# Five blocks of the second feed-forward stage's first GEMM placed inside the last steps of the attention

### What does this kernel compute?

```python
def _L0_attn_ref(x, Wq, Wk, Wv, Wo):
    B, S, _ = x.shape
    q = (x @ Wq.T).reshape(B, S, N_HEADS, HEAD_DIM).transpose(0, 2, 1, 3)
    k = (x @ Wk.T).reshape(B, S, N_HEADS, HEAD_DIM).transpose(0, 2, 1, 3)
    v = (x @ Wv.T).reshape(B, S, N_HEADS, HEAD_DIM).transpose(0, 2, 1, 3)
    q = _apply_rope(q)
    k = _apply_rope(k)
    scores = jnp.einsum('bhqd,bhkd->bhqk', q, k) / np.sqrt(HEAD_DIM).astype(np.float32)
    scores = jnp.where(causal, scores, -jnp.inf)
    attn = jax.nn.softmax(scores, axis=-1)
    out = jnp.einsum('bhqk,bhkd->bhqd', attn, v)
    ...
    return out @ Wo.T

def _L0_ffn_ref(x, w1, b1, w2, b2):
    w1q = _bit_quant(w1)
    w2q = _bit_quant(w2)
    h = jnp.einsum('bsd,fd->bsf', x, w1q) + b1
    h = jax.nn.gelu(h, approximate=False)
    return jnp.einsum('bsf,df->bsd', h, w2q) + b2

x = x + 0.5 * _L0_ffn_ref(_layernorm(x, axis=-1), ...)
x = x + _L0_attn_ref(_layernorm(x, axis=-1), ...)
x = x + 0.5 * _L0_ffn_ref(_layernorm(x, axis=-1), ...)
```

### Which lines change?

The layer norm, transpose and split of the second feed-forward's chunk 0 move from period 15 to period 14 of the attention. Of the 8 blocks of its first GEMM, TensorE does five inside the attention: block 0 in period 15 ahead of `OT(p, 0)`, block 1 in period 15 ahead of `WO`, block 2 in period 16 ahead of `OT(p, 0)`, block 3 behind it, and block 4 ahead of `WO`. They go to banks 0 to 4, and the remaining blocks 5, 6 and 7 to banks 5, 0 and 1. The GELU table is loaded at the end of ScalarE's attention code and no longer at the start of the second feed-forward, and chunk 0 of that stage is written out ahead of the loop. All arithmetic stays.

```diff
--- before.py
+++ after.py
@@ -16,6 +16,7 @@
 HD = D // HEADS
 KC = D // P
 FC = F // P
+AHEAD = 5
 TILES = BATCH * SEQ // P
 CT = 4
 CHUNKS = TILES // CT
@@ -159,6 +160,18 @@
                 nc.vector.tensor_tensor(xt_lo[:, k, :], banks[k][:], xt_hi[:, k, :].bitcast(F32), ALU.subtract)\
                   .then_inc(xt_lo_s, 1)
 
+        def hidden(c, f, to, x=(xt_hi, xt_lo)):
+
+            for i, (k, part) in enumerate((k, part) for part in x for k in range(KC)):
+                last = nc.tensor.matmul(to[:], w1q[:, k, f * P:(f + 1) * P], part[:, k, :], start=i == 0, stop=i == 2 * KC - 1)
+            last.then_inc(h_ready, 1)
+
+        def hidden_ahead(pe, f):
+            if f == 0:
+                pe.wait_ge(xt_hi_s, KC * (CHUNKS + 2))
+                pe.wait_ge(xt_lo_s, KC * (CHUNKS + 2))
+            hidden(CHUNKS, f, banks[f])
+
         def constants(pool):
             for n, (m, value) in enumerate(((ident, 0.0), (minus_half, -0.5), (ones_mean, 1.0 / (D * F)), (ident_b, 0.0),
                                             (mask_qk, 0.0), (mask_kq, 0.0), (pad_cols, 0.0),
@@ -189,6 +202,7 @@
             base = phase * CHUNKS
             norm = phase * (CHUNKS + 1)
             h_bank, y_bank = banks[2:6], banks[6:8]
+            in_turn, from_zero = h_bank + h_bank, banks[0:6] + banks[0:2]
             with nc.sbuf_tensor(f"g{phase}", [P, FC, CN], F32) as g, \
                     nc.sbuf_tensor(f"g_hi{phase}", [P, FC, CN], F32R) as g_hi, \
                     nc.sbuf_tensor(f"g_lo{phase}", [P, FC, CN], F32R) as g_lo, ExitStack() as staging:
@@ -356,8 +370,8 @@
 
                 @block.scalar
                 def _(act):
-                    act.preload_act_table(ACT.Gelu)
                     if phase == 0:
+                        act.preload_act_table(ACT.Gelu)
                         act.sem_inc(g_ready, 4)
                         with nc.allow_non_contiguous_dma(reason="b1 is 4 KiB in all"):
                             act.dma_start(b1c[:], b1.rearrange("(c p) -> p c", p=P)).then_inc(bias_in, 16)
@@ -366,9 +380,10 @@
                     def chunk(c, more):
                         gc = c + base
                         first = phase == 0 and isinstance(c, int) and c == 0
+                        of = from_zero if phase == 1 and isinstance(c, int) and c == 0 else in_turn
                         for f in range(FC):
                             act.wait_ge(h_ready, FC * gc + f + 1)
-                            nc.scalar.activation(g[:, f, :], h_bank[f % 4][:], ACT.Gelu, bias=b1c[:, f:f + 1]).then_inc(g_ready, 1)
+                            nc.scalar.activation(g[:, f, :], of[f][:], ACT.Gelu, bias=b1c[:, f:f + 1]).then_inc(g_ready, 1)
                             if f - 1 in BY_ACT or (first and f > 0):
                                 act.wait_ge(g_ready, 4 + FC * gc + f)
                                 nc.scalar.copy(g_hi[:, f - 1, :], g[:, f - 1, :]).then_inc(ghi_act, 1)
@@ -392,7 +407,9 @@
                         act.wait_ge(attw_in, 80)
                         for hi, _, full, _ in att_weights:
                             nc.scalar.copy(hi[:], full[:]).then_inc(attw_hi, 1)
-                    with act.Fori(1 - phase, LAST) as c:
+                    else:
+                        chunk(0, True)
+                    with act.Fori(1, LAST) as c:
                         chunk(c, True)
                     chunk(LAST, phase == 0)
 
@@ -407,6 +424,8 @@
                         gc = c + base
                         n = c + norm
                         first = phase == 0 and isinstance(c, int) and c == 0
+                        opening = phase == 1 and isinstance(c, int) and c == 0
+                        into = from_zero if opening else in_turn
                         pe.wait_ge(xt_hi_s, KC * n + KC)
                         pe.wait_ge(xt_lo_s, KC * n + KC)
                         for f in range(FC):
@@ -415,11 +434,13 @@
                             if f == FC // 2 and first:
 
                                 pe.wait_ge(s_quant, 2)
-                            pe.wait_ge(g_ready, FC * gc + f + 1)
-                            for i, (k, part) in enumerate((k, part) for part in (xt_hi, xt_lo) for k in range(KC)):
-                                last = nc.tensor.matmul(h_bank[f % 4][:], w1q[:, k, f * P:(f + 1) * P], part[:, k, :],
-                                                        start=i == 0, stop=i == 2 * KC - 1)
-                            last.then_inc(h_ready, 1)
+                            if opening and f < AHEAD:
+                                continue
+                            if opening and f > AHEAD:
+                                pe.wait_ge(g_ready, 4 + FC * gc + f - AHEAD)
+                            elif not opening:
+                                pe.wait_ge(g_ready, FC * gc + f + 1)
+                            hidden(gc, f, into[f])
                         def second(t, f):
                             for part in (g_hi, g_lo):
                                 last = nc.tensor.matmul(y_bank[t % 2][:, 0:D], part[:, f, t * P:(t + 1) * P], w2q[:, f, :],
@@ -450,14 +471,16 @@
 
                         pe.wait_ge(s_quant, 1)
                         chunk(0, True)
-                    with pe.Fori(1 - phase, LAST) as c:
+                    else:
+                        chunk(0, True)
+                    with pe.Fori(1, LAST) as c:
                         chunk(c, True)
                     chunk(LAST, phase == 0)
 
         feed_forward(0)
         attention(nc, sem, banks, scratch, res, (wqk_hi, wqk_lo), (wv_hi, wv_lo), (wo_hi, wo_lo), cos_t, sin_t, ident, ident_b, mask_qk, mask_kq, minus_rows,
                   fence_q, fence_k, pad_cols, stats, normaliser, mean, rstd, xn, xt_hi, xt_lo,
-                  CHUNKS + 1, moments, ln_stats, ln_apply, transpose_x, round_xt, split_xt)
+                  CHUNKS + 1, moments, ln_stats, ln_apply, transpose_x, round_xt, split_xt, hidden_ahead)
         feed_forward(1)
 
 
@@ -508,7 +531,7 @@
 
 def attention(nc, sem, banks, scratch, res, wqk, wv, wo, cos_t, sin_t, ident, ident_b, mask_qk, mask_kq, minus_rows,
               fence_q, fence_k, pad_cols, stats, normaliser, mean, rstd, xn, xt_hi, xt_lo,
-              following, moments, ln_stats, ln_apply, transpose_x, round_xt, split_xt):
+              following, moments, ln_stats, ln_apply, transpose_x, round_xt, split_xt, hidden_ahead):
     s_ring, t_ring, o_bank, mixed = banks[0:3], banks[3:5], banks[5], banks[6:8]
     turn_bank = o_bank
     mt_bank = s_ring[2]
@@ -641,7 +664,7 @@
                         split_max(p, 0)
                     if p.has(3):
                         rotate(p, 0)
-                    if p.known and p.p == BATCH - 1:
+                    if p.known and p.p == BATCH - 2:
                         moments(pool, following)
                 else:
                     if p.has(3):
@@ -849,11 +872,12 @@
                         middle(p, 1)
                 if p.has(1):
                     copy_max(p, h)
-                if p.known and p.p == BATCH - 1 and h == 1:
+                if p.known and p.p == BATCH - 2 and h == 1:
                     round_xt(act, following)
 
             act.preload_act_table(ACT.Exp)
             periods(act.Fori, step)
+            act.preload_act_table(ACT.Gelu)
 
         @block.tensor
         def _(pe):
@@ -1009,9 +1033,18 @@
                         S(p, n)
                     if p.has(0):
                         T(p, n)
+                closing = p.known and p.p == BATCH - 1
+                last = p.known and p.p == BATCH
                 if h == 0:
+                    if closing:
+                        hidden_ahead(pe, 0)
+                    if last:
+                        hidden_ahead(pe, 2)
                     if p.has(-1):
                         OT(p, 0)
+                    if last:
+                        pe.wait_ge(t_done, UNITS * BATCH)
+                        hidden_ahead(pe, 3)
                     if p.has(3):
                         QK(p)
                 else:
@@ -1023,11 +1056,14 @@
                         OT(p, 1)
                     if p.has(4, 2):
                         XT(p)
+                    if closing:
+                        hidden_ahead(pe, 1)
+                    if last:
+                        hidden_ahead(pe, 4)
                     if p.has(-1):
                         WO(p)
-                    if p.known and p.p == BATCH - 1:
+                    if p.known and p.p == BATCH - 2:
                         pe.wait_ge(s_done, UNITS * BATCH)
-                        pe.wait_ge(mt_sb, 2 * BATCH)
                         transpose_x(pe, following)
                 if p.has(1):
                     MT(p, h)
```

### What did one profiled run look like?

The page is one execution under the profiler, slowest core; times in us unless marked ns, Lnnn a source line. Parts: engine busy times, 40 slices in busy tenths (PEclk is TensorE's granted clock), DMA queues, the critical chain, the costliest instruction groups (busy, mean ns, idle before and its releaser), DMA issues. The chain is left out here.

```text
span 627.2 us, 17977 instructions
## 1 busy us (share of the span) xinstructions
PE 572.7 (91%) x6596; PEld 499.9 (80%) x6596; DVE 465.9 (74%) x943; ACT 336.1 (54%) x595; POOL 248.9 (40%) x446
## 2 busy tenths in 40 slices
PE   1899999999468999999999999999986899999997
PEld 1688888888457888888888888887764788888886
DVE  5977777777569788888888797877643577777764
ACT  1764444443315667666667666567554544444442
POOL 5484333432726444543535435433120333433320
PEclk9999999999979999999999999999999799999999
DMA  8430000000486766455666555656300000000001
GB/s 270 136 98 2 0 0 0 0 0 4 124 243 182 198 178 194 141 172 158 197 178 170 153 156 169 188 162 195 106 4 1 1 33 33 33 33 33 33 33 34
DMA packets 71140, 63.42 MB, mean 101 GB/s; under 512 B 4130, under 2 KB 64322, under 8 KB 71106
## 3 DMA queue, kind: packets, MB, share of 16 engines
q1 hardware_dynamic: 69922, 62.81, 34.4%
q10 hardware_dynamic: 1184, 0.14, 0.2%
HBM read 33.03 MB, written 29.36 MB: 99 GB/s over the span
## 5 line engine op out<-in xcount | busy, mean ns | idle before, releaser
L680 DVE TENSOR_REDUCE mx<-bank 128x2 f32<-128x512 f32 (+1 forms) x192 | 118.6, 683 | 41.0 <-PE bank L868 40.9
L425 PE MATMUL bank<-w2q,g_hi 128*128 128x256 f32 x512 | 124.5, 284 | 1.7 <-DVE g_lo L308 1.4
L371 ACT ACTIVATE g<-bank,b1c 128x512 f32<-128x512 f32 x128 | 88.3, 690 | 66.5 <-PE bank L420 63.1
L425 PE MATMUL bank<-w2q,g_lo 128*128 128x256 f32 x512 | 122.5, 280 | 0.0
L797 ACT ACTIVATE probs<-bank 128x512 f32<-128x512 f32 x192 | 111.1, 597 | 9.7 <-PE bank L868 1.7
L425 PEld LDWEIGHTS bank<-w2q,g_hi 128*128 128x128 f32 x512 | 96.5, 188 | 3.3 <-DVE w2q L318 1.3
L425 PEld LDWEIGHTS bank<-w2q,g_lo 128*128 128x128 f32 x512 | 96.4, 188 | 0.7
L308 DVE TENSOR_TENSOR g_lo<-g,g_hi 128x512 fp32r<-128x512 f32 x128 | 83.9, 688 | 3.5
L420 PE MATMUL bank<-xt_hi,w1q 128*128 128x512 f32 x256 | 82.9, 406 | 3.3 <-DVE xt_lo L159 1.8
L420 PE MATMUL bank<-xt_lo,w1q 128*128 128x512 f32 x256 | 82.0, 402 | 0.0
L254 POOL TENSOR_TENSOR res<-res,b2h 128x1024 f32 (+1 forms) x16 | 38.3, 2391 | 98.3 <-DVE xn L139 72.4
(11 more groups left out here) (118 smaller groups left out, 1145.0 us busy)
## 6 DMA issues: line engine op xcount, KB each, us to landing
qk_slots<-parts SPq DMA_DIRECT2D x32, 384.0 KB, 3.7
q<-qk_slots SPq DMA_DIRECT2D x32, 384.0 KB, 4.0
k<-qk_slots SPq DMA_DIRECT2D x32, 384.0 KB, 4.7
qk_slots<-parts SPq DMA_DIRECT2D x32, 256.0 KB, 3.3
res<-x SPq DMA_DIRECT2D x8, 512.0 KB, 3.5
qk_slots<-parts SPq DMA_DIRECT2D x32, 128.0 KB, 3.2
out<-res SPq DMA_DIRECT2D x8, 512.0 KB, 2.9
w1f<-w1t SPq DMA_DIRECT2D x2, 512.0 KB, 6.9
```

The costliest lines, as they stand in the source:

```text
L371: nc.scalar.activation(g[:, f, :], h_bank[f % 4][:], ACT.Gelu, bias=b1c[:, f:f + 1]).then_inc(g_ready, 1)
L425: last = nc.tensor.matmul(y_bank[t % 2][:, 0:D], part[:, f, t * P:(t + 1) * P], w2q[:, f, :], start=f == 0 and part is g_hi, stop=f == FC ...
L680: nc.vector.tensor_reduce(o, i, AX.X, ALU.max).then_inc(s_done, 1)
```

### How long did it take before?

| what | value |
| --- | --- |
| measured time, median of 3 runs (lowest to highest) | 626.81 us (624.5 to 628.22) |
| the profiled execution: its own time / its span | 629.51 us / 627.2 us |
| TensorE (PE) matmuls busy | 572.7 us, 91% of the span |
| VectorE (DVE) busy | 465.9 us, 74% |
| ScalarE (ACT) busy | 336.1 us, 54% |
| GpSimd (POOL) busy | 248.9 us, 40% |
| first feed-forward, attention, second feed-forward | the attention block ends and the second feed-forward begins at about 490.4 us |
| start of the first GEMM of the second feed-forward / of its second GEMM | 490.93 us / 500.50 us |

### What was predicted before the run?

TensorE was taken to bound most of the kernel, chains the seam of the two stages. Terms -3.3 - 1.2 + 0.9 + 0.4 + 2.0 = -1.2 us gave 625.6 us, range 622.8 to 628.4.

### What happened to the run time?

About level: a run takes 0.32% less time than it did.

The changed kernel takes 625.9 us (median of 20 executions, 624.68 to 627.18), the kernel before, in the same comparison, 628.46 us (20 executions, 623.58 to 630.01). The ratio is 0.9968, with a 95% interval of 0.9954 to 0.9982: 2.0 us faster, 1.1 to 2.9 (the medians by themselves lie 2.6 us apart). The profiled execution took 624.68 us, with a span of 622.7 us against 627.2.

What follows compares the result with a forecast made beforehand.

Steps and rivals of the forecast that it cites:

- The chunk would shrink by 3.3 us: First chunk of the second feed-forward: with five blocks ready GELU starts at once and VectorE needs about 9.5 us, minus 3.3.
- Filled waits keep the clock up: Period 16: if filled gaps keep the clock up, WO of batch 15 takes 1.7 instead of 2.9 us, minus 1.2.
- Block 0 costs 0.9 us: Period 15: block 0 stands ahead of a chain TensorE already waits for 0.9 us at its end, plus 0.9 us.
- Blocks 2 and 3 cost 0.4 us: Period 16: blocks 2 and 3 overfill TensorE's waits, plus 0.4 us.
- VectorE's wait for `rstd` in period 14 costs 2.0 us: Period 14: six row maxima start some 2.3 us late behind the norm, scores wait, about 2.0 us pass on.
- the transposes of the moved norm cost period 14 what they give back in period 15: Periods 14 and 15: the transposes cost period 14 the 1.0 us that they give back in period 15.
- The way to a slower kernel: Second GEMM keeps pace with g_lo, clock falls to half for some 4 us; with period 14's stall 630 us; slower: 0.14.

### Why was the prediction right on the time, and wrong on where it comes from?

The forecast was 625.6 us, 1.2 us less than before, no change by the bound of 0.5%. Measured were 625.9 us and a ratio of 0.9968 (0.9954 to 0.9982), a gain of 2.0 us that is real and small. That the time agrees to 0.3 us is luck. The forecast started from 626.81 us, the median of three executions, where twenty gave 628.46, and the gain that it took off was 1.2 us, where the medians of twenty differ by 2.6. The two errors, some 1.7 and 1.4 us, nearly cancel.

**The main cause.** The gain is mostly TensorE's clock at the seam of the two stages. In the profiled execution before, TensorE was busy 1.55 of 4 us while it waited for other engines in period 16, the last of the attention, and the granted clock fell from 1.00 to 0.50 (2.4 to 1.2 GHz). The output projection (`WO`) and the first two and a half blocks of the next stage ran at that clock, until TensorE had been busy without a break from 490.9 to about 495 us. Blocks put into these waits keep it up. A kernel with the norm left in period 15 and three blocks in period 16, whose results were thrown away and done again, took 625.75 us, a ratio of 0.9964 (0.9947 to 0.998): 2.3 us less than before, of which up to 0.3 us is not the clock but the first matmul of the stage, which starts earlier. With the results used it took 624.56 us, 0.9938 (0.9917 to 0.9959): having them ready adds about 1.6 us.

The kernel before gives the price of the fall with no edit at all: of its 32 executions beside the experiments, 20 had a mean clock of 0.984 or less and a median of 629.3 us, 7 had 0.989 or more and a median of 625.8. The 53 executions of the four kernels with blocks in the waits had a mean clock of at least 0.987.

The Trainium skill, in "TensorE: Matmul & The Clock Gate", section "Part 1: The HAM clock gate (the "warmup" mystery)", describes a monitor that sets the clock by how busy the array has recently been, over a window that runs freely, not tied to the kernel. The two levels in our traces agree. That the same waits lower the clock in one execution and not in another fits such a window; no run here shows the window itself.

**The budget from the traces**, against the profiled execution before:

- Clock, output projection: -1.25 us (12 matmuls of `WO` at full speed).
- Clock, first chunk: -2.1 us. Without results ahead and with the clock up the chunk, from the stage's start to VectorE's last `g_lo`, takes 10.4 us in three kernels (the norm alone moved; five blocks thrown away; three blocks thrown away), and it took 12.79 before.
- First matmul of the stage: -0.3 us, the rest of that difference. It comes 0.16 us behind the stage's first GpSimd instruction in every changed kernel, 0.48 before, and with no results ahead VectorE waits for the first block's GELU (1.37 us in the kernel with the norm alone moved). No run has this alone.
- Results ready: -1.6 us (10.4 to 8.84 us). With three blocks ahead it is 8.85 us, so the fourth and fifth bring nothing. VectorE sets the pace: it is busy without a gap from 490.41 to 499.01 us.
- Norm, transpose and split in period 14 in place of 15: +1.2 us. In the kernel where that alone was moved and the clock stayed up, the stage started where it did before (40.08 and 40.13 us after the first row maxima of period 14), so it cost what `WO` gained.
- Block 0 ahead of the transposes of period 15: +0.94 us. Blocks longer than their waits in period 16: +0.2 us.

The sum is -2.8 us (with the unrounded terms). The timed gain is smaller, 2.0 us, because the kernel before does not lose its clock each time. Where the clock would have stayed up, the change costs by the same budget 2.4 us and saves 1.9, a loss of 0.5 us; measured, the 7 executions of the kernel before at 0.989 or more and the changed kernel are equally fast, 625.8 and 625.9 us.

The 1.6 us for the results belong to the results and the earlier load of the GELU table together. With the load at the start of the stage, as before, it ended 1.3 us after the stage began, and no GELU could have started sooner; with the results thrown away the first GELU starts 1.36 us after the stage's start, with both it starts at once. No run has the results without the earlier load.

**The steps of the prediction.**

- The chunk would shrink by 3.3 us "with five blocks ready". It shrank by 3.95, and the reason was mis-assigned: 2.1 of it is the end of the half clock and only 1.6 the ready results. The prediction had noted that the first GEMM ran "partly at half clock" but gave the whole term to the blocks. The size was off since the chunk took 8.8 us and not 9.5: VectorE begins with the statistics 0.24 us after the stage's start, while ScalarE does the first GELUs, and then never waits. ScalarE's two GELUs back to back take 1.26 us for the first pair and 1.31 for the last, though one alone takes 0.69; how much that adds no run shows. The Trainium skill states such an overlap of back-to-back ACTIVATEs, about 93 ns, in "ScalarE: Activation LUTs", section "What ACT_TABLE_LOAD costs"; the trace has 0.12 to 0.07 us.
- Filled waits keep the clock up, and `WO` takes 1.2 us less: right, 1.25 us. That it fell in every execution before was assumed from one profile, and is not so.
- Block 0 costs 0.9 us: right, 0.94. It stands ahead of a chain at the end of which TensorE waits for `att` as long as before, 0.90 us.
- Blocks 2 and 3 cost 0.4 us for being longer than their waits: 0.2.
- VectorE's wait for `rstd` in period 14 costs 2.0 us: mis-sized. The later row maxima started 2.04 us late (2.3 was forecast), but TensorE had free banks to run ahead, waited 0.65 us, and the first later chain, the transposes of `att`, was 1.44 us late; 1.2 us was left at the seam. That the transposes of the moved norm cost period 14 what they give back in period 15 held.
- The way to a slower kernel, a clock that falls while TensorE waits for `g_lo`, did not happen: TensorE was busy 4.79 of the 5.8 us from 493.2 to 499.0 at a clock of 1.00.

### What carries over to other kernels?

Before TensorE work is moved across a seam, look at the granted clock there, and price the clock and the moved work apart: here matmuls with no use in three waits gave about 2 us, and their results about 1.6 more. Three blocks were enough for the engine behind them, so only as many should move as fit into the waits; the room for the other two was paid for with a stall of VectorE and with 0.94 us on a chain, and the kernel with three blocks and the norm left in place is at 0.9938 (0.9917 to 0.9959) where the change is at 0.9968 (0.9954 to 0.9982). One profile is one execution: where the clock may or may not fall, read the mean clock of many executions before one trace is taken for the kernel.

### What was not expected of the hardware?

The fall of the clock at the seam is a matter of chance. In the kernel before and in the one with only the norm moved, TensorE has the same last waits: from the end of `PV`, the product with v, to the start of `WO` it is busy 1.35 of 4.27 us in both profiled executions. In the first the granted clock fell to 0.50 within that stretch, at about 485.2 us, in the second it stayed at 1.00. Over 32 executions of the kernel before, the mean clock lay between 0.977 and 0.992. Filling the waits also narrows the spread: 20 executions of the changed kernel lay within 2.5 us (624.68 to 627.18), 20 of the kernel before in the same comparison within 6.4 us (623.58 to 630.01).
